# A graph attention kernel whose edge stage gathers each pair of tiles once and keeps its products in buffers of their own

### What is the reference?

```python
h = (x @ W).reshape(n, HEADS, HID)
a_s = jnp.einsum('nhc,hc->nh', h, att_src)
a_d = jnp.einsum('nhc,hc->nh', h, att_dst)
e = jax.nn.leaky_relu(a_s[src] + a_d[dst], NEG_SLOPE)
m = jax.ops.segment_max(e, dst, num_segments=n)
ex = jnp.exp(e - m[dst])
denom = jax.ops.segment_sum(ex, dst, num_segments=n)
alpha = ex / denom[dst]
msg = h[src] * alpha[:, :, None]
out = jax.ops.segment_sum(msg, dst, num_segments=n)
```

### What was edited?

Each edge stage gathers 416 pairs once each, into a ring of 32 kept pairs, by source indices that it loads again from the input. Each step takes the block number of its item from the list, subtracts it from the item's number, and reads the pair that this names in the ring. Before GpSimd fills a place again it reads from a list made in the first stage how many steps must have made their messages, and waits for that many. It counts the landed pairs, four at a time, for ScalarE. Messages go to a buffer of four steps (`msgs`), and the tails of the scores go to `tails`, from which ScalarE copies them to `msgs` step by step. ScalarE copies the scores out pair by pair, in two halves of a group. The list costs some small operations of VectorE and one store in the first stage.

```diff
@@ gat_edges, set-up
+    KEPT, QUAD = 32, 4
+    got = s.swdge("ring", RING, [PAIRS // QUAD // RING * 2 * QUAD * 16] * RING)
...
+    def kept_rows(eng, item):
+
+        block = eng.value_load(s.blk[0:1, 2 * item:2 * item + 1], min_val=max(0, item - PAIRS + 1), max_val=min(item, BLOCKS - 1))
+        pair = item - block
+        return bass.ds((pair & (KEPT - 1)) * 2, 2)
@@ GpSimd
-            def gather(g, u):
-                pool_wait(pool, s, idx_ok, g + 1)
-                for n in range(SCORED):
-                    if n % 2 == 0 and not peeled(g, 2):
-                        pool_wait(pool, s, agg_ok, (g - 2) * STEPS_IN + n // 2 + 1)
-                    pool.indirect_dma_start(out=ring[:, u * SCORED + n, :], out_offset=None, in_=h_rows,
-                                            in_offset=bass.IndirectOffsetOnAxis(ap=s.idx[:, u, n:n + 1], axis=0)).then_inc(got[u][0], 16)
-            run_all(SCORED_GROUPS, 2, gather)
+            pool.wait_ge(lists_in, 32)
+
+            def arrived(n):
+
+                sem, before = got[n % RING]
+                pool.wait_ge(sem, (n // RING + 1) * 2 * QUAD * 16 + before)
+                pool.sem_inc(landed, QUAD)
+            for pair in range(PAIRS):
+                if pair >= KEPT:
+                    pool_wait(pool, s, msg_ok, pool.value_load(done[0:1, 2 * (pair - KEPT):2 * (pair - KEPT) + 1], min_val=1, max_val=STEPS))
+                for n in (2 * pair, 2 * pair + 1):
+                    pool.indirect_dma_start(out=ring[:, n % (2 * KEPT), :], out_offset=None, in_=h_rows,
+                                            in_offset=bass.IndirectOffsetOnAxis(ap=src_d[:, n:n + 1], axis=0)).then_inc(got[pair // QUAD % RING][0], 16)
+                if pair % QUAD == 1 and pair >= QUAD:
+                    arrived(pair // QUAD - 1)
+            arrived(PAIRS // QUAD - 1)
@@ SyncE
+            sp.dma_start(src_d, a["src_t"][:, 0:2 * PAIRS]).then_inc(lists_in, 16)
+            sp.dma_start(done, s.done_line.rearrange("n o -> o n")[:, 0:2 * PAIRS]).then_inc(lists_in, 16)
@@ ScalarE
-            def source(g, u, more):
-                act.wait_ge(got[u][0], ((g - u) * 8 + 16) * SCORED + got[u][1])
-                if not (isinstance(g, int) and g == 0):
+            def source(g, half):
+
+                if half == 0 and g:
                     act.wait_ge(fall_ok, g)
-                nc.scalar.activation(heads(x3[:, 1, :]), ring[:, u * SCORED:(u + 1) * SCORED, SUMS:ROW].rearrange("p s h -> p h s"), ACT.Copy).then_inc(asc_ok, 1)
-                if more:
-                    stage(g + 2, u)
+                places = [(q, kept_rows(act, g * STEPS_IN + q)) for q in range(8 * half, 8 * half + 8)]
+                pairs_in = act.value_load(need[0:1, 2 * g + half:2 * g + half + 1], min_val=1, max_val=PAIRS)
+                act.wait_ge(landed, pairs_in)
+                for q, place in places:
+                    last = nc.scalar.activation(heads(x3[:, 1, :])[:, :, 2 * q:2 * q + 2], ring[:, place, SUMS:ROW].rearrange("p k h -> p h k"), ACT.Copy)
+                if half:
+                    last.then_inc(asc_ok, 1)
@@ ScalarE, select
+                if q == 0:
+                    act.wait_ge(tail_ok, g + 1)
+                nc.scalar.activation(msgs[:, pair % SELS, :, SUMS:ROW], heads(tails[:, g % 2, :])[:, :, 2 * q:2 * q + 2].rearrange("p h k -> p k h"), ACT.Copy)
@@ ScalarE, group
-                        if q == 7:
-                            source(g + 1, 1 - u, more)
+                        if q in (6, 7):
+                            source(g + 1, q - 6)
@@ TensorE, collect
-                    last = t.matmul(ps[:, bank[q % 4], 0:ROW], sel[:, q % SELS, k, :], ring[:, u * SCORED + 2 * q + k, :], start=(k == 0), stop=(k == 1))
+                    last = t.matmul(ps[:, bank[q % 4], 0:ROW], sel[:, q % SELS, k, :], msgs[:, pair % SELS, k, :], start=(k == 0), stop=(k == 1))
@@ VectorE, message
-                r = u * SCORED + 2 * q
-                rows = ring[:, r:r + 2, 0:SUMS].rearrange("p k (h f) -> p k h f", h=HEADS)
+                item = g * STEPS_IN + q
+                place = kept_rows(dve, item)
+                by_head = lambda t: t.rearrange("p k (h f) -> p k h f", h=HEADS)
+                if item >= SELS:
+                    dve.wait_ge(agg_ok, item - SELS + 1)
                 e = heads(ex[:, u, :])[:, :, 2 * q:2 * q + 2].rearrange("p h k -> p k h").unsqueeze(3).broadcast_to([P, 2, HEADS, HEAD])
-                v.tensor_tensor(rows, rows, e, ALU.mult).then_inc(msg_ok, 1)
+                v.tensor_tensor(by_head(msgs[:, item % SELS, :, 0:SUMS]), by_head(ring[:, place, 0:SUMS]), e, ALU.mult).then_inc(msg_ok, 1)
```

More of the change, by code:

```diff
@@ L160, in build @@
         s.block_line = dram("block_line", (SLOT_COLS, 1), I32)
+        s.done_line = dram("done_line", (SLOT_COLS, 1), I32)
         s.ident = sb("ident", [P, P])
@@ L198, in build @@
         phase(nc, s, gat_nodes, a)
-        phase(nc, s, gat_edges, s.h_rows[0])
+        phase(nc, s, gat_edges, a, s.h_rows[0])
         phase(nc, s, gat_between, a)
-        phase(nc, s, gat_edges, s.h_rows[1])
+        phase(nc, s, gat_edges, a, s.h_rows[1])
         phase(nc, s, gat_out, a, out)
@@ L277, in prepare @@
     jg, bg, tg = (small(GROUPS) for _ in range(3))
-    t_slot, bi = small(SLOT_CHUNKS, I32), small(SLOT_CHUNKS, I32)
+    t_slot, bi, di = (small(SLOT_CHUNKS, I32) for _ in range(3))
+    j1, df = (small(SLOT_CHUNKS) for _ in range(2))
     flat = lambda v: v.rearrange("p c e -> p (c e)")
@@ L324, in blocks @@
                     sp.dma_start(s.block_line.rearrange("(c p) o -> p (c o)", p=P), bi).then_inc(st_blk, 16)
+                    sp.dma_start(s.done_line.rearrange("(c p) o -> p (c o)", p=P), di).then_inc(put, 16)
                 sp.wait_ge(st_blk, 16)
@@ L356, in _ @@
             sp.wait_ge(made, 16)
-            sp.wait_ge(put, 16 * 11)
+            sp.wait_ge(put, 16 * 12)
         @block.gpsimd
@@ L407, in slots @@
                 dve.wait_ge(mm_q, 1)
+                v.tensor_scalar(j1, jf, 1.0, None, ALU.add)
                 step(v.tensor_scalar(qb, s.ps[:, 4, 0:48], float(PAIRS - 1), None, ALU.min))
-                step(v.tensor_tensor(qb, qb, s.iota[:, 0:48], ALU.add))
                 def blocks_of(n, jv, bv):
@@ L414, in blocks_of @@
                     step(v.tensor_reduce(bv, c3, AX.X, ALU.add))
+                blocks_of(SLOT_CHUNKS, j1, df)
+                v.tensor_tensor(di, df, j1, ALU.add)
+                step(v.tensor_tensor(qb, qb, s.iota[:, 0:48], ALU.add))
                 blocks_of(SLOT_CHUNKS, jf, bf)
@@ L1093, in place, with gat_edges @@
         v.tensor_copy(self.all[:, :, FEAT:FEAT + 8], s.ps[:, 5, 0:16].rearrange("p (h f) -> p h f", h=2)).then_inc(q["prep_ok"], 1)
-def gat_edges(nc, s, h_rows):
-    idx_ok, parts_ok, hot_ok, look_ok, own_ok, asc_ok, tr_ok, scan_ok, max_ok, maxT_ok = (s.sem(n) for n in
-        ("idx_ok", "parts_ok", "hot_ok", "look_ok", "own_ok", "asc_ok", "tr_ok", "scan_ok", "max_ok", "maxT_ok"))
+def gat_edges(nc, s, a, h_rows):
+    parts_ok, hot_ok, look_ok, own_ok, asc_ok, tr_ok, scan_ok, max_ok, maxT_ok = (s.sem(n) for n in
+        ("parts_ok", "hot_ok", "look_ok", "own_ok", "asc_ok", "tr_ok", "scan_ok", "max_ok", "maxT_ok"))
     diff_ok, ex_ok, tail_ok, fall_ok, f_ok, f1_ok, scale_ok, factor_ok, zero_ok = (s.sem(n) for n in
@@ L1104, in gat_edges @@
     seg_in, lin_in, lo_in = ([s.sem(n) for _ in range(2)] for n in ("seg_in", "lin_in", "lo_in"))
-    turns = [(SCORED_GROUPS + 1 - u) // 2 for u in range(2)]
-    got = s.swdge("got_h", 2, [t * SCORED * 16 for t in turns])
+    lists_in, landed, need_ok = s.sem("lists_in"), s.sem("landed"), s.sem("need_ok")
+    KEPT, QUAD = 32, 4
+    got = s.swdge("ring", RING, [PAIRS // QUAD // RING * 2 * QUAD * 16] * RING)
+    assert PAIRS % (QUAD * RING) == 0 and RING * QUAD == KEPT
     ring = s.big_ring
@@ L1122, in gat_edges @@
     parts_flat = parts.rearrange("p k q n -> p (k q n)")
-    rest = part(BLOCKS * 8).rearrange("p (k n) -> p k n", n=8)
-    wide = part(BLOCKS * 8).rearrange("p (k n) -> p k n", n=8)
+    msgs = part(SELS * 2 * ROW).rearrange("p (b k f) -> p b k f", b=SELS, k=2)
+    tails = part(2 * P).rearrange("p (u n) -> p u n", u=2)
+    src_d = s.src_x[:, 0:2 * PAIRS]
+    done = s.w8[0:1, 0:2 * PAIRS].bitcast(I32)
+    HALVES = 2 * SCORED_GROUPS
+    need, ends_at, at_block = s.w8[0:1, 832:832 + HALVES].bitcast(I32), s.w8[0:1, 896:896 + HALVES], s.w8[0:1, 960:960 + HALVES]
+    rest, wide = (msgs.rearrange("p b k f -> p (b k f)")[:, n * BLOCKS * 8:(n + 1) * BLOCKS * 8].rearrange("p (k n) -> p k n", n=8) for n in range(2))
     x3 = part(3 * P).rearrange("p (t n) -> p t n", t=3)
@@ L1136, in gat_edges @@
     fall, f1, fe = (part(HEADS)[0:1, :] for _ in range(3))
-    assert o[0] <= BLOCKS * FEAT
+    assert o[0] <= BLOCKS * FEAT, o[0]
+    def kept_rows(eng, item):
+        block = eng.value_load(s.blk[0:1, 2 * item:2 * item + 1], min_val=max(0, item - PAIRS + 1), max_val=min(item, BLOCKS - 1))
```

(29 more changed lines are left out.)

### What did one profiled run look like?

How to read it: one execution, slowest core, us unless ns; L and a number is a source line. 1 busy time by engine, 2 the same in 40 slices (tenths; PEclk the granted TensorE clock), 3 DMA queues, 4 the chain that set the end, 5 groups by cost and what they waited for, 6 DMA issues and landing times. The chain is left out here.

```text
span 4470.3 us, 74504 instructions
## 1 busy us (share of the span) xinstructions
PE 3187.1 (71%) x14837; PEld 2040.8 (46%) x14837; DVE 3094.7 (69%) x7986; ACT 2604.8 (58%) x7955; POOL 2953.8 (66%) x3014
## 2 busy tenths in 40 slices
PE   4699999999999965566666666656466666666560
PEld 3344444444444654444444454444344444444450
DVE  7799999999999665555555565567456555555568
ACT  3599999999999422344444344445344444444447
POOL 2266666666666104777777777746777777777756
PEclk8899999999999987777787777778677777777775
DMA  5333333333333224454554554524455455454535
GB/s 163 103 98 98 98 98 98 98 98 98 98 98 98 83 78 141 130 141 133 138 141 132 140 141 130 142 62 144 131 141 140 130 142 138 133 141 133 138 84 176
DMA packets 274638, 541.45 MB, mean 121 GB/s; under 512 B 73156, under 2 KB 161983, under 8 KB 274240
## 3 DMA queue, kind: packets, MB, share of 16 engines
q0 software_dynamic: 134912, 376.36, 31.5%
q1 hardware_dynamic: 132308, 154.29, 10.9%
q10 hardware_dynamic: 7020, 6.40, 0.4%
HBM read 495.47 MB, written 41.31 MB: 120 GB/s over the span
## 5 line engine op out<-in xcount | busy, mean ns | idle before, releaser
L1156 POOL DMA_INDIRECT arena<-h_rows,idx x1856 | 1871.3, 1008 | 825.7 <-issue 530.1
L1300 PE MATMUL ps<-arena,z 128*128 128x264 f32 x3712 | 1249.2, 484 | 131.5 <-DVE arena L1406 131.3
L753 POOL DMA_INDIRECT arena<-y_rows,idx x928 | 899.1, 969 | 540.4 <-ACT arena L784 261.1
L1414 DVE TENSOR_TENSOR z<-ps,z 128x264 f32 x928 | 396.5, 427 | 1011.4 <-PE ps L1300 1002.3
L1300 PEld LDWEIGHTS ps<-arena,z 128*128 128x128 f32 x3712 | 822.8, 237 | 295.2 <-DVE arena L1406 154.9
L782 ACT ACTIVATE arena<-arena 128x128 f32<-128x128 f32 x2784 | 903.1, 389 | 0.0
L827 PE MATMUL ps<-arena 128*128 128x512 f32 x1856 | 872.7, 593 | 0.0
L1220 ACT ACTIVATE z<-z 128x256 f32<-128x256 f32 x928 | 380.5, 410 | 528.9 <-PE ps L1300 527.4
L1212 ACT ACTIVATE z<-iota,dst_x 128x128 f32<-128x128 f32 x1856 | 641.4, 393 | 24.5
L1406 DVE TENSOR_TENSOR arena<-arena,z 128x520 f32<-128x520 f32 x928 | 639.4, 689 | 0.1
L827 PEld LDWEIGHTS ps<-arena 128*128 128x128 f32 x1856 | 353.2, 190 | 444.9 <-issue 342.1
(11 more groups left out here) (230 smaller groups left out, 3436.5 us busy)
## 6 DMA issues: line engine op xcount, KB each, us to landing
z<-lo_rows SPq DMA_DIRECT2D x116, 512.0 KB
arena<-h_rows,idx POOLq DMA_INDIRECT x1856
arena<-y_rows,idx POOLq DMA_INDIRECT x928, 2.8
z<-seg_rows SPq DMA_DIRECT2D x232, 64.0 KB
h_rows<-arena SPq DMA_DIRECT2D x98, 132.0 KB, 1.7
arena<-h_rows SPq DMA_DIRECT2D x98, 132.0 KB, 2.4
res_rows<-z SPq DMA_DIRECT2D x98, 128.0 KB, 1.8
arena<-res_rows SPq DMA_DIRECT2D x98, 128.0 KB, 2.1
```

The lines of the kernel that those rows point to most:

```text
L753: pool.indirect_dma_start(out=ring[:, r, :], out_offset=None, in_=s.y_rows, in_offset=bass.IndirectOffsetOnAxis(ap=rows_of[:, u, n:n + 1], ...
L1156: pool.indirect_dma_start(out=ring[:, u * SCORED + n, :], out_offset=None, in_=h_rows, in_offset=bass.IndirectOffsetOnAxis(ap=s.idx[:, u, ...
L1300: last = t.matmul(ps[:, bank[q % 4], 0:ROW], sel[:, q % SELS, k, :], ring[:, u * SCORED + 2 * q + k, :], start=(k == 0), stop=(k == 1))
L1414: v.tensor_tensor(dst, ps[:, bank[q % 4], 0:ROW], dst, ALU.add).then_inc(z_ok, 1)
```

### How fast was the old version?

| | before |
|---|---|
| median of 3 runs | 4467.25 us (4465.75 to 4472.18) |
| the profiled execution's own time | 4472.08 us |
| its span | 4470.3 us |
| TensorE matmuls busy | 3187.1 us (71%) |
| VectorE busy | 3094.7 us (69%) |
| ScalarE busy | 2604.8 us (58%) |
| GpSimd busy | 2953.8 us (66%) |
| gathers of `h_rows` (L1156), both edge stages | 1856, 1871.3 us busy |
| first and last start of the gathers of the first edge stage | 1723.7 and 2939.34 us |
| mean granted TensorE clock | 0.832 |

### Faster or slower?

Change in run time: +10.1%.

The changed kernel takes 4919.67 us (4918.05 to 4923.55, 8 runs), the kernel before 4469.38 us beside it: the ratio is 1.1009, 95% interval 1.0997 to 1.1021. It is 450 us slower, or 7.8 us for each of the 58 groups of the two edge stages.

What follows compares the result with a forecast made beforehand. GpSimd's gathers were taken to bound the edge stages: 4467 us, less 251 for saved gathers, plus 20 for starts, later notice and small loads, plus 15 for GpSimd's register load and wait, gives 4251 us; range 4205 to 4440 us.

Steps and rivals of the forecast that it cites:

- The gathers: GpSimd in the two edge stages: 832 gathers a stage in place of 928, at 1.31 us each, take 251 us off.
- The bound: Two attention edge stages: GpSimd's gathers set the pace, 1.31 us each, 1.00 us of it busy; the computation waits.
- ScalarE's room: ScalarE's added copies: at 41% busy it carries about 5 us more a group, 34 us under the gathers' 37.6 us.
- VectorE's message: VectorE's products of a step, put in their own buffers: the same instruction as before, so no added cost.
- GpSimd's load: GpSimd's new register load and wait on a register, once a pair: mostly hidden under a gather's 1.00 us, 15 us left.
- the only open term: GpSimd's new register load and register wait, once a pair: the term left open, put at 15 us.
- the way to the other side: GpSimd's load and wait not hidden: 0.4 us or more on 832 pairs adds 333 us, 4569 us; slower given 0.19.

### Why was the prediction wrong?

**The cause.** The change is 10% slower, 4919.67 against 4469.38 us, because ScalarE and VectorE, which read the ring, must now find each place in it at run time, by a register load and arithmetic in their queues. That halts ScalarE for 14 us a group and makes a step of VectorE 1.87 us long, where it could be 0.95 us. With ScalarE's values written in as constants the changed kernel took 4341.99 us, with VectorE's alone 4513.55 us, and with both 4260.28 us. So the changed kernel's loads and arithmetic on those two engines cost 659 us, and the rest of the change, the saved gathers included, brings only 206 us.

**The gathers (right).** I forecast that 192 gathers fewer, at 1.31 us each, take 251 us off while the gathers set the pace. With both engines' places as constants the gathers set the pace again and 206 us of it are left: 4260.28 us, within 10 us of the 4251 us that I gave to the whole change. The bound was read well; that it would remain the bound was not.

**ScalarE's room (wrong, the first step that failed).** I took one small copy a step and 16 copies a group, on an engine 41% busy, for some 5 us a group, and compared 29 + 5 = 34 us with the 37.6 us of a group's gathers. Each half group in fact begins with nine register loads in a row, 0.53 us each in the queue, and ScalarE starts nothing for 4.95 and 4.12 us; the eight copies behind take 2.46 us, since the arithmetic for one address comes ahead of each. That is 14.0 us a group. The busy share could not show it, as loads and address arithmetic are not counted as busy. Nor is it work that others can run past: TensorE's transpose waits for the second eight copies, 9.81 us in one group, and VectorE's sum behind it 11.49 us. Over both stages that transpose stood 608.6 us. It had stood 573.9 us before, when ScalarE waited there for gathers; fewer gathers should have shortened that wait, and the halts took its place. With ScalarE's loads kept and only its addresses as constants the kernel took 4683.6 us; of the 578 us that ScalarE's values cost beside VectorE's, 342 us are the loads and 236 us the arithmetic.

**VectorE's message (wrong).** I counted the products in their own buffers as the same instruction. The instruction is (689 ns before, 701 ns after), but it came with a second register load a step and an address, 0.63 + 0.36 us of queue time. One load a step had been hidden, though barely: the queue went round in 0.88 us under steps of 0.95 us, and the message had 0.1 us of idle time in all. Two aren't: the queue goes round in 1.87 us, which is what a step takes with 1.13 us of work in it, and the message's issue gaps are 416.9 us. The Trainium skill, "Perfetto Trace Analysis", in its section "DVE / Act Engine Instruction (TENSOR_ADD, Activation, etc)", says that the sequencer goes on to the next instruction once it has pushed one into the wait queue. The trace agrees: the load for the sum starts 0.025 us after the message does, and with one load a step it was hidden under the work; the steps with two show that what is hidden ends where the queue's own time exceeds the engine's.

**How the two add up.** A group takes 49.5 us, from one second half to the next. From 3037.0 us, where ScalarE stops, to 3052.0 us, where its second eight copies are done, go 15 us; the other 34.5 us are about 15 steps of 1.87 us (28 us) and VectorE's pieces for the next group. Alone either costs far less. Beside the 4260.28 us with both engines' places as constants, VectorE's loads alone cost 82 us (4341.99 us): the gathers still start every 1.33 us, and the time is lost behind the last gather of each stage. ScalarE's alone cost 253 us (4513.55 us), as the steps between the halts, short again, make up a part. Together they cost 659 us.

**GpSimd's load (right as hidden, wrong as the only open term).** I took it as mostly hidden, and named a load of 0.4 us or more for each pair, not hidden, as the way to the other side, at 4569 us. The load was there (292 ns and 147 ns for its range) but under the gather ahead of it: the gap stayed at 0.30 us, and with constants in its place the kernel took 4921.25 us, no change. I looked for the cost on the engine that was at its limit, and it came on the two that were not. What GpSimd had saved it gave back in waits: 662.4 us for messages, with a full ring, up to 12.7 us at a time.

**What was free before.** The kernel before with eighteen register loads a group added to ScalarE's queue, their values unused, took 4468.77 us, ratio 1.0001. There ScalarE stood 11.88 us a group for the gathers at this place. The change shortens that wait by its saving in gathers, some 4.3 us a group (96 x 1.31 / 29), and at the same time lays 14 us of halts and 0.45 us x 16 = 7 us of VectorE's gaps beside it. VectorE's gaps alone still fit under what is left, the halts don't, and the two together far less.

### What carries over to other kernels?

Before an address is made a run-time one, count the queue of each engine that will use it: here 0.53 to 0.63 us for a load with its range check and 0.31 to 0.36 us for the address of each instruction that uses the place. Compare the sum with the engine's work per step; busy shares leave all of it out. A batch of loads in one place halts an engine even if its average has room, unless the engine waits there for another anyway. And when a change relieves the engine at its limit, look for the new limit on every engine that has to take up the work, not on the relieved one.

### What did the runs show of the hardware?

- The record of a register load is 271 to 330 ns on ScalarE, VectorE and GpSimd; with those of its range check it is 442 ns on ScalarE and 513 ns on VectorE. From its start to that of the next queue instruction behind the check go 0.53 us on ScalarE and 0.63 us on VectorE. The Trainium skill, "DMA: Bandwidth & Descriptors", in the section "Latency and other measured facts", states a floor of about 600 ns for `tensor_load`. The records of this case's loads, of one word from on-chip memory, are half of that, and nine in a row on ScalarE took 4.8 us with their checks, 0.53 us each; where they differ, the measurement stands.
- Eight copies of 128x8 on ScalarE took 0.89 us at constant addresses and 2.46 us at addresses from registers, 0.31 us each. With copies this small the queue sets the pace, not the engine.
- VectorE's queue took 0.88 us for a step with one load, hidden under steps of 0.95 us, and 1.87 us for one with two loads and an address, which was then the length of the step.
- A load ahead of an indirect gather cost GpSimd nothing that shows: it ran while the gather before it was under way, and the gap of 0.30 us was the same with and without it.
